# A fused two-layer transformer on one core: moving three feed-forward products inside the attention-probability stretches

## What was changed

In both stretches of each group (sequence b0 with tiles 6 to 9, b1 with tiles 12 to 15) the order of TensorE's work changes. The down product that stood between parts 2, 3 and parts 4, 5 now stands ahead of part 2. The gate product that stood behind parts 4, 5 stands ahead of them, and the up product that stood behind `values` 0 stands ahead of parts 6, 7. The next down product moves from behind parts 10, 11 to behind parts 8, 9, ahead of `values` 1. The instructions, the buffers and the orders of all other engines are the same.

```diff
                 probs(b0, 0, 1)
                 up_v(b1)
                 up1(7)
+                down1(6)
                 probs(b0, 2, 3)
-                down1(6)
+                gate1(8)
                 probs(b0, 4, 5)
-                gate1(8)
+                up1(8)
                 probs(b0, 6, 7)
                 values(b0, 0)
-                up1(8)
                 probs(b0, 8, 9)
+                down1(7)
                 values(b0, 1)
                 probs(b0, 10, 11)
-                down1(7)
                 values(b0, 2)
                 gate1(9)
                 values(b0, 3)
...
                 probs(b1, 0, 1)
                 up1(13)
+                down1(12)
                 probs(b1, 2, 3)
-                down1(12)
+                gate1(14)
                 probs(b1, 4, 5)
-                gate1(14)
+                up1(14)
                 probs(b1, 6, 7)
                 values(b1, 0)
-                up1(14)
                 probs(b1, 8, 9)
+                down1(13)
                 values(b1, 1)
                 probs(b1, 10, 11)
-                down1(13)
                 values(b1, 2)
                 gate1(15)
                 values(b1, 3)
```

## What the kernel has to compute

```python
xn = _layernorm(x, axis=-1)
x = x + attention(xn) + ffn(xn)

# attention: 16 heads of 16, causal, latent-projected q and kv, part of q and k rotated
scores = jnp.einsum('bhqd,bhkd->bhqk', q_full, k_full) * scale
scores = jnp.where(causal[None, None], scores, -jnp.inf)
probs = jax.nn.softmax(scores, axis=-1)
y = jnp.einsum('bhqk,bhkd->bhqd', probs, v)
return y.transpose(0, 2, 1, 3).reshape(B, T, C) @ W_o.T + b_o

# ffn: weights dequantised from 4 bits, 2048 wide
gate = jnp.einsum('th,nh->tn', xt, Wg)
up = jnp.einsum('th,nh->tn', xt, Wu)
gelu = jnp.tanh(0.7978845608028654 * (gate + 0.044715 * gate ** 3)) * gate * 0.5 + gate * 0.5
out = jnp.einsum('tn,hn->th', gelu * up, Wd)
```

## The kernel as it stood

| what | value |
|---|---|
| time, median of 3 | 740.99 us (737.3 to 742.22) |
| profiled execution | 743.5 us, its span 741.7 us |
| PE (TensorE matmul) busy | 678.0 us, 91% |
| DVE (VectorE) busy | 503.1 us, 68% |
| ACT (ScalarE) busy | 395.4 us, 53% |
| POOL (GpSimd) busy | 360.0 us, 49% |
| granted TensorE clock, mean | 0.982 of full speed |

### One profiled run, no edit

The page is one execution under the profiler, slowest core; times in us unless marked ns, Lnnn a source line. Parts: engine busy times, 40 slices in busy tenths (PEclk is TensorE's granted clock), DMA queues, the critical chain, the costliest instruction groups (busy, mean ns, idle before and its releaser), DMA issues.

```text
span 741.7 us, 13283 instructions
## 1 busy us (share of the span) xinstructions
PE 678.0 (91%) x4670; PEld 543.7 (73%) x4670; DVE 503.1 (68%) x964; ACT 395.4 (53%) x694; POOL 360.0 (49%) x299
## 2 busy tenths in 40 slices
PE   8997987789979899999999999989999999999996
PEld 5775866778869778777777777677777777777774
DVE  6888778247646758594775776585858487558645
ACT  4662423246544665562865483675566395538263
POOL 3326684716665645273536364263627263326353
PEclk9999999889998999999999999999999999999999
DMA  8528845668775675230004112003303000302100
GB/s 314 179 72 285 302 142 196 208 197 251 251 243 179 196 277 161 100 84 5 1 30 132 40 36 52 1 2 106 93 2 87 2 1 30 75 13 52 35 2 29
DMA packets 66804, 82.76 MB, mean 112 GB/s; under 512 B 7090, under 2 KB 50354, under 8 KB 66738
## 3 DMA queue, kind: packets, MB, share of 16 engines
q1 hardware_dynamic: 63156, 73.39, 31.4%
q0 software_dynamic: 3072, 8.39, 3.5%
q10 hardware_dynamic: 512, 0.13, 0.1%
HBM read 40.34 MB, written 28.84 MB: 93 GB/s over the span
## 4 chain that ended last, share of the span: by engine, by line
PE 48%; ACT 10%; issue 8%; DVE 7%; SPq 2%; POOL 1%; ACTq 1%; DMA 0%; POOLq 0%; DVEq 0%
PE acc L661 4%; PE acc L663 3%; PE acc L662 3%; PE ring L1002 3%; PE pm L661 3%; PE pm L663 3%; PE pm L662 3%; PE pv L661 2%; PE pv L663 2%; PE pv L662 2%; ACT act L1495 2%; PE ring L1032 2%; PE ring L1004 2%; ACT L1495 1%; PE ring L1034 1%
## 5 line engine op out<-in xcount | busy, mean ns | idle before, releaser
L1605 POOL TENSOR_TENSOR hl<-hf,hh 128x512 fp32r<-128x512 f32 (+1 forms) x76 | 100.4, 1322 | 235.3 <-ACT hh L1286 235.2
L1286 ACT ACTIVATE hh<-hf 128x512 fp32r<-128x512 f32 (+1 forms) x76 | 47.7, 629 | 75.4 <-DVE hf L2157 56.1
L661 PE MATMUL acc<-hh,wh 128*128 128x512 f32 (+1 forms) x168 | 70.2, 418 | 6.4 <-POOL hl L1605 6.4
L2221 DVE TENSOR_REDUCE mx<-ring 128x2 f32<-128x512 f32 (+1 forms) x96 | 61.6, 682 | 9.7 <-PE ring L1004 9.6
L663 PE MATMUL acc<-hl,wh 128*128 128x512 f32 (+1 forms) x168 | 66.4, 395 | 0.0
L662 PE MATMUL acc<-hh,wl 128*128 128x512 f32 (+1 forms) x168 | 66.3, 394 | 0.0
L2157 DVE TENSOR_TENSOR hf<-hf,pv 128x512 f32<-128x512 f32 x64 | 43.6, 681 | 30.7 <-PE pv L663 26.2
L1744 POOL TENSOR_TENSOR pl<-act,ph 128x512 f16<-128x512 f32 x32 | 41.7, 1302 | 34.3 <-ACT ph L1500 31.4
L1477 ACT ACTIVATE hf<-pm 128x512 f32<-128x512 f32 x56 | 33.4, 596 | 45.2 <-PE pm L663 38.7
L1032 PE MATMUL ring<-qT,kT 98*128 98x256 bf16 (+1 forms) x256 | 43.8, 248 | 12.1 <-ACT act L1495 12.1
L661 PE MATMUL pv<-xh,wh 128*128 128x512 f32 x128 | 53.5, 418 | 0.0
(11 more groups left out here) (294 smaller groups left out, 2130.0 us busy)
## 6 DMA issues: line engine op xcount, KB each, us to landing
w4s<-w4hl SPq DMA_DIRECT2D x16, 512.0 KB
ws<-qs SPq DMA_DIRECT2D x12, 512.0 KB, 5.2
qT<-qp SPq DMA_DIRECT2D x96, 64.0 KB
kT<-kp SPq DMA_DIRECT2D x96, 64.0 KB
xs<-yg SPq DMA_DIRECT2D x2, 2944.0 KB, 12.9
ys<-act SPq DMA_DIRECT2D x22, 256.0 KB
stage<-w SPq DMA_DIRECT2D x8, 608.0 KB, 4.9
xh<-xs SPq DMA_DIRECT2D x12, 256.0 KB
```

What stands on the lines that cost most here:

```text
L661: pe.matmul(o, w_hi, x_hi, start=first, stop=False, skip_group_check=True)
L1286: a.activation(h_parts(n)[0][0:rows, :], hf[0:rows, n % 2, :], ACT.Copy).then_inc(s_hh, 1)
L1605: return pool.tensor_tensor(dst, src, hi.bitcast(F32), ALU.subtract)
L2221: v.tensor_reduce(mx[:, i, h0:h0 + nh], ring[j % 2][:, :].rearrange("p (n k) -> p n k", n=nh), AX.X, ALU.max).then_inc(s_mx, 1)
```

## Expected

TensorE, busy 91% of the span, was taken to bound the second layer. Per stretch 0.77 us won against 0.8 to 1.0 given back meant 0 to 2 us lost over eight: 741.5 us forecast, range 736.5 to 745.5 us.

## On the chip

The kernel now needs 0.61% more time.

| | before | changed |
|---|---|---|
| median of 42 runs each | 742.0 us | 746.58 us |
| ratio, with 95% interval | | 1.0061 (1.0049 to 1.0074) |
| profiled execution, its span | 743.5 us, 741.7 us | 752.57 us, 750.7 us |

The change made the kernel slower by 0.61%, about 4.5 us.

What follows compares the result with a forecast made beforehand.

Steps and rivals of the forecast that it cites:

- the small forecast shift: Whole kernel: 0 to 2 us lost over eight stretches; chance 0.84 for a time within 1%.
- The saved waits: TensorE ahead of parts 2 and 3: the down product fills both waits, 0.77 us won per stretch, 6.2 us over eight.
- The wait ahead of part 9: TensorE within a stretch: a new wait comes ahead of part 9 while that ahead of part 11 goes; no size given.
- Given back through ScalarE, VectorE and GpSimd: After part 2: ScalarE waits some 0.6 us, low halves slip as much, last `values` may start 0.1 to 0.4 us later.
- The slot of `values` 1: At `values` 1, now behind a down product: ScalarE's slot is freed some 0.2 us later.
- The sum: Per stretch: 0.77 us won, 0.8 to 1.0 given back, so 0 to 0.25 us lost; times eight, 0 to 2 us.
- The strongest way to the other side: Within stretches: VectorE absorbs the slip, part 11's wait goes too, 1.3 us won in eight stretches, 731 us; faster-by-over-1% chance 0.09.

Runs made afterwards that it cites:

- the first experiments: Against the changed kernel: second down product put back, 1.0055; part 2 ahead of the first down product, 1.0132. GpSimd's low halves light: old order 0.9955, changed order 1.0007.

## Looking back

### Why the prediction was wrong

The prediction was 741.5 us, no change that counts, in a range up to 745.5 us. The kernel became 0.61% slower (1.0049 to 1.0074), 742.0 to 746.58 us, just above the range. The sign of the small forecast shift was right and its size was not: 0 to 2 us were forecast, about 4.5 us came. The step that failed is the sum of what is given back inside a stretch: 0.8 to 1.0 us against 0.77 us won. In a stretch of a group's first sequence (b0) the 0.77 us were given back and 0.57 us more, because a slip that was to shrink on its way to the last `values` arrived there with 0.48 us.

**The main cause.** TensorE's new order does two things later that other engines need, and each of them alone holds the end of the stretch. Part 2's score bank is written behind a down product, so its exponential starts 0.67 us later (4.94 us behind the start of the stretch, for 4.27), and the low halves on GpSimd follow with 0.68 us: this chain came last in the changed kernel. And `values` 1 now stands behind a down product; it frees the slot (one of the six buffers of rounded exponentials) in which ScalarE rounds part 9, which comes at 14.21 us for 13.73: this chain ends close ahead of the first. They meet at GpSimd's low half of part 9, which in the changed kernel started at 15.17 us, when GpSimd was done with the low half of part 7 (15.20 us), while ScalarE had rounded part 9 by 14.84 us. With the second down product put back alone, the kernel kept its loss (ratio 1.0055). With only that product moved, it was 1.0112. With GpSimd's low halves made light, three quarters of their columns left out, the changed order was still 3.25 us slower than the old one (740.67 and 737.42 us). With both, the product put back and the low halves light, the sign turned: a b0 stretch of 17.97 us against 18.57 in the old order, and a ratio of 0.9896 (0.9848 to 0.9943) where the old order, made light alike, had 0.9955 (0.9934 to 0.9975).

**The saved waits: right.** It said that the down product fills the waits ahead of parts 2 and 3, 0.77 us. They are gone from the trace, and the 0.6 us won with both chains away show that most of this time was there to be had. The 6.2 us for eight stretches took the stretch read for all: in the b1 stretches the two waits are 0.97 to 1.23 us, and over the eight stretches 7.7 us. The wait ahead of part 9 came as it said, without a size: 0.80 us in each stretch.

**Given back through ScalarE, VectorE and GpSimd: right in kind, too small; the step that failed.** It said that ScalarE would wait some 0.6 us for part 2 (measured 0.57) and that the low half of part 5 would slip from 438.30 to about 438.9 us, that is by 0.6 us (measured 0.68: 9.54 us behind the start for 8.86). But it let this shrink to 0.1 to 0.4 us at the last `values`; there 0.48 us were left. VectorE did start the rounding of part 10 0.41 us earlier than before (15.36 for 15.77 us), but beside GpSimd's low half of part 9 it took 1.30 us for 0.41, so the low half of part 10 and the last `values` came 0.47 and 0.48 us late. What held `values` 2 was not VectorE's reduction, which the prediction had at 444.4 us in the old trace's time, 0.36 us late: it came 0.45 us earlier than before (14.15 for 14.60 us), since the subtraction ahead of it took 0.69 us, for 1.43. The low half of part 7 on GpSimd ended at 15.20 us, and `values` 2 began at 15.42 us, 0.26 us earlier than before. The profile writes this wait down to VectorE's reciprocal, which was done at 14.97 us.

**The slot of `values` 1: a term put too small.** It said that `values` 1 behind a down product frees ScalarE's slot some 0.2 us later, and did not carry that to the end. In the changed kernel the rounding of part 9 is 0.48 us later than before, and with this move alone 0.70 us, of which 0.63 us reach the end of the stretch. A TensorE step between part 9 and `values` 1 lies on the chain that runs `values` 1, rounding and low half of part 9, rounding and low half of part 10, last `values`.

**The sum.** It had 0 to 0.25 us lost per stretch, though a last `values` 0.1 to 0.4 us late is by itself a stretch 0.1 to 0.4 us longer, 0.8 to 3.2 us in eight; even that is short of the 4.5 us. Measured at a clock of 1.00: 0.57 us for b0 (0.49 inside, 0.08 behind), 0.18 us for b1, 0.25 us in the last, together 3.1 us. The 0.18 us are from one stretch and are taken for three. The other 1.4 us aren't found in the stretches. The changed kernel's runs have a mean granted clock of 0.980, the 27 runs of the kernel before beside the first experiments 0.983, and over those 27 a clock lower by 0.01 went with 3.3 us more, by which 0.003 is about 1 us, an estimate. Whether the order brings the lower clock or chance does, no run here tells.

**The strongest way to the other side** was that VectorE absorbs the slip in its gaps and 1.3 us per stretch are won, for 731 us. It didn't come. With the second product put back and the low halves light the kernel did take 731.94 us, but that the numbers are alike is chance: some 3 us of it are the lighter low halves themselves (the kernel before took 737.42 us with them and 740.3 us without), and 0.60 us were won per b0 stretch and 0.90 us per b1 stretch.

### What to carry to other kernels

Before a product is moved ahead to fill a wait of the bounding engine, write down for each step that it now precedes whose buffer that step fills or frees, and follow both kinds to the end of the stage: here a bank filled 0.67 us late and a slot freed 0.48 us late each gave back the whole gain. When two chains end together, undoing one shows no gain, which isn't evidence that it is harmless; try each alone and both together. A short wait on the bounding engine may be the slack of the chain behind it, not time that can be won.

### What the runs showed of the hardware

VectorE and GpSimd slowed one another by amounts that mattered here. In the changed kernel, VectorE and then GpSimd:

```profile
443.73 1.55 DVE L2255 TENSOR_TENSOR pl<-act,ph 128x512 f16<-128x512 f32 x1
...
447.69 0.69 DVE L2255 TENSOR_TENSOR pl<-act,ph 128x512 f16<-128x512 f32 x1
...
449.55 1.30 DVE L2250 CAST ph<-ex 128x512 f16<-128x512 f32 x1
```

```profile
443.39 1.34 POOL L1744 TENSOR_TENSOR pl<-ex,ph 128x512 f16<-128x512 f32 x1
444.70 1.60 POOL L1744 TENSOR_TENSOR pl<-act,ph 128x512 f16<-128x512 f32 x1
...
447.84 1.55 POOL L1744 TENSOR_TENSOR pl<-ex,ph 128x512 f16<-128x512 f32 x1 [0.36 <-DVE ph L2250]
449.36 1.20 POOL L1744 TENSOR_TENSOR pl<-act,ph 128x512 f16<-128x512 f32 x1
```

The VectorE subtraction of 443.73 us was issued while a GpSimd subtraction ran (443.39 to 444.73) and took 1.55 us; one issued 0.15 us ahead of GpSimd's (447.69 and 447.84) took 0.69 us, and GpSimd's took 1.55 us. GpSimd's of 444.70, issued while VectorE still worked, took 1.60 us; the shortest, issued while VectorE was idle, took 1.16 us. The cast of part 10 took 1.30 us beside GpSimd, and 0.41 us in the kernel before, where GpSimd was idle. The reductions, which read a PSUM bank, took 0.57 to 0.58 us in either case. The Trainium skill's page "SBUF — State Buffer", section "Who interferes with whom", says that a VectorE instruction with two SBUF inputs contends with a GpSimd instruction that reads SBUF, that a cast can contend when it runs in a two-port mode, that whoever issues first holds the shared ports for its whole instruction, and that a reduction doesn't contend on this chip. The trace agrees for the subtraction and for the order of issue, by the numbers above; the slower cast and the steady reductions fit it, though no run here shows the cast's mode or a reduction that reads SBUF. The same instruction cost from 0.41 to 1.39 us (the cast) or from 0.69 to 1.56 us (the subtraction) in these traces, depending on a shift of some tenths of a microsecond, and a chain over these two engines can't be summed from one trace's durations once its start moves.
